# One block for the prologue and the fills, and the coverage check and most reciprocals moved into attention's last slots

### Which function is being tuned?

```python
# x (4, 1024, 256); 16 heads of 64; 8 experts
mod = (_silu(c) @ wmod).reshape(4, 6, 1, 256)
sa, ca, ga, sb, cb, gb = (mod[:, i] for i in range(6))
ga = (2 * (ga >= 0) - 1) * jnp.maximum(jnp.abs(ga), 0.25)       # gb in the same way
h = _layernorm(x) * (1 + ca) + sa
x = x + ga * attention(h, Wq, Wkv, Wout, b_out, pos_emb)
h = _layernorm(x) * (1 + cb) + sb
x = x + gb * mixture_of_experts(h, gate_w, gate_b, expert_w, expert_b)

# attention: CoPE positions, counted back from the end of the row
G = sigmoid(sim); P = minimum(reverse_cumsum(G), 63)
E = q @ pos_emb
sim = sim + (P - floor(P)) * E[ceil(P)] + (1 - (P - floor(P))) * E[floor(P)]
out = softmax(sim) @ v
```

### Which lines change?

- `prologue` and `near_fill` become one block. The modulation's weights come in two parts, and tokens of all four batches are loaded at once into buffers of attention and of the feed-forward weights. VectorE does the constants first, then statistics and normalising of each batch, and the gates of all batches last. The first batch's h is written straight into attention's buffer, and the weights of the first two pairs are loaded in this block.
- The first six projections use four banks in place of one, and the two remainders of a couple follow each other.
- The coverage check stands in the last slot of `near_attention`; the sums of the first three batches are loaded, inverted and stored there. `feed_forward` does this for the last batch only, behind its first loads.
- `fill` is part of the guarded `attention` block (which inverts the three batches' sums again if it runs).

```diff
@@ prologue, sync @@
+            load(0)
+            for i, cols in enumerate((slice(0, 2 * D), slice(2 * D, 6 * D))):
+                sp.dma_start(wm[:, :, cols], ...).then_inc(wm_loaded[i], 16)
+                load(1 + i)
+            load(3)
+            for half in range(2):
+                sp.dma_start(pos[half * DH:(half + 1) * DH, :], pos_emb).then_inc(pos_loaded, 16)
+            for n in range(2):
+                for which, (src, off) in enumerate(((Wq, 0), (Wkv, 0), (Wkv, H * DH))):
+                    sp.dma_start(m.wd[n][:, :, which, :], ...).then_inc(m.loaded[n], 16)
             for b in range(B):
                 sp.wait_ge(h_done, 4 * b + 4)
-                sp.dma_start(hT_d[b], hT[b % 2][:, :, :]).then_inc(stored[b % 2], 16)
+                for k in range(KC):
+                    sp.dma_start(hT_d[b][:, k, :], hT[b][k]).then_inc(stored, 16)
@@ prologue, tensor @@
+            pe.wait_ge(silu_done, 1)
+            pe.wait_ge(wm_loaded[0], 16)
+            modulation(pm, range(4))
+            pe.wait_ge(consts_made, 3)
+            turn(0)
+            pe.wait_ge(wm_loaded[1], 16)
+            modulation(pm_late, range(6, 10))
+            turn(1)
+            pe.wait_ge(silu_done, 2)
+            for b in range(B):
+                gate(b)
+                if b + 2 < B:
+                    turn(b + 2)
@@ prologue, vector (constants first) @@
+            statistics(0)
+            normalise(0)
...
+            for b in range(1, B):
+                statistics(b)
+                normalise(b)
...
+            for b in range(B):
+                gates(b)
@@ near_attention, tensor @@
         for i in range(6):
-            pe_project(pe, 0, 0, i, 0, 1, 0)
-            if i in SPLITS:
-                pe_remainder(pe, 0, i)
+            pe_project(pe, 0, 0, i, 0, 1, 0, banks[i % 4], i - 3)
+            if i % 4 == 1:
+                pe_remainder(pe, 0, i - 1, banks[0])
+                pe_remainder(pe, 0, i, banks[1])
...
+            if s == UB + 2:
+                pe.wait_ge(compared, 2)
+                pe.wait_ge(row_set, G)
+                pe.matmul(m.pM[0:1, 0:1], m.zmax[:, 0:1], consts["one"][:, :], start=True, stop=True).then_inc(counted, 1)
@@ near_attention, vector, behind the last slot @@
+        dve.tensor_scalar(m.top[:, :], consts["most"][:, :], WINDOW - 1 - CAP + 0.5, None, ALU.is_gt).then_inc(compared, 1)
+        dve.wait_ge(compared, 1)
+        dve.reduce_max(m.zmax[:, 0:1], m.top[:, :], AX).then_inc(compared, 1)
+        dve.wait_ge(sums_loaded, 16 * (B - 1))
+        for b in range(B - 1):
+            dve.reciprocal(batch_recip[:, b, :], batch_recip[:, b, :]).then_inc(recip_made, 1)
+        dve.wait_ge(counted, 1)
+        dve.tensor_copy(flag[0:1, 0:1], m.pM[0:1, 0:1]).then_inc(flagged, 1)
@@ near_attention, sync @@
-        load_tokens(sp, 0)
-        load_pair(sp, 0, 0)
-        load_pair(sp, 1, 1)
...
+            if s == UB:
+                sp.wait_ge(proj_mm, PJ * PAIRS)
+                sp.wait_ge(stored, 32 * PB * UP * (B - 1))
+                for b in range(B - 1):
+                    sp.dma_start(batch_recip[:, b, :], batch_sums(sums_d, b)).then_inc(sums_loaded, 16)
         run(sp, slot)
+        for b in range(B - 1):
+            sp.wait_ge(recip_made, b + 1)
+            sp.dma_start(batch_sums(recip_d, b), batch_recip[:, b, :]).then_inc(recip_stored, 16)
@@ feed_forward, sync @@
-            for b in range(B):
-                sp.dma_start(sums[:, b, :], batch_sums(sums_d, b)).then_inc(sums_loaded, 16)
             load(0, 0)
-            for b in range(B):
-                sp.wait_ge(recip_made, b + 1)
-                sp.dma_start(batch_sums(recip_d, b), sums[:, b, :]).then_inc(recip_stored[min(b, 1)], 16)
-            sp.wait_ge(recip_stored[0], 16)
             load_recips(0, 0)
+            sp.dma_start(sums[:, :], batch_sums(sums_d, B - 1)).then_inc(sums_loaded, 16)
             load(1, 1)
-            sp.wait_ge(recip_stored[1], 16 * (B - 1))
             load_recips(1, 1)
+            sp.wait_ge(recip_made, 1)
+            sp.dma_start(batch_sums(recip_d, B - 1), sums[:, :]).then_inc(recip_stored, 16)
+            sp.wait_ge(recip_stored, 16)
@@ the whole @@
-        prologue(nc, L0_attn_x, L0_c, L0_wmod, hT_d, w.gates, consts)
         with ExitStack() as inner:
             m = NearBuffers(nc, inner)
-            near_fill(nc, m, L0_attn_pos_emb, consts)
+            prologue(nc, L0_attn_x, L0_c, L0_wmod, L0_attn_Wq, L0_attn_Wkv, L0_attn_pos_emb, hT_d, m, w, consts)
...
-            coverage(nc, m, consts, flag)
...
-            fill(nc, m, L0_attn_pos_emb, consts, flag)
```

More of the change, by code:

```diff
@@ new lines, in prologue @@
+        wm = room[:, 0:KC * 6 * D].rearrange("p (k n) -> p k n", k=KC)
+        siluB = room[:, KC * 6 * D:KC * 6 * D + KC * B * 128].rearrange("p (k b n) -> p k b n", k=KC, b=B)
+        rows = lambda t: t.rearrange("p (t d) -> p t d", d=D)
+        xt = [rows(m.zs[0][:, :]), rows(m.zs[1][:, :]), rows(m.zs[3][:, :]),
+              rows(w.wo[:, :, :].rearrange("p a n -> p (a n)"))]
+        xn = rows(m.zs[2][:, :])
+        hT = [[m.hTb[:, k, :] for k in range(KC)]]
+        for b in range(1, B):
+            flat = xt[b].rearrange("p t d -> p (t d)")
+            hT.append([flat[:, k * N:(k + 1) * N] for k in range(KC)])
@@ new lines, in prologue @@
+        sgn, mag = m.T[:, 0:512], m.C[:, 0:512]
+        pos, diff, steps_i = m.pr[0][:, 0:PTS], m.pr[1][:, 0:PTS], m.T3[:, 0:WP]
+        pm, pm_late, pg = m.pO, m.pM, m.pT
+        pt = [m.pS[i // 2][:, i % 2 * 512:i % 2 * 512 + 512] for i in range(4)]
+        cT, en, silu = sb("cT", [128, KC, B]), sb("en", [128, KC, B]), sb("silu", [128, KC, B])
+        st, mv = sb("st", [128, 8, 6]), [sb(f"mv{i}", [128, 8, 2]) for i in range(2)]
+        rs = [sb(f"rs{i}", [128, 8]) for i in range(2)]
+        eps = sb("eps", [128, 1])
@@ new lines, in prologue @@
+        c_loaded, pos_loaded = sem("a_c_loaded"), sem("a_pos_loaded")
+        x_loaded = [sem(f"a_x_loaded{b}") for b in range(B)]
+        wm_loaded = [sem("a_wm_first"), sem("a_wm_rest")]
+        exp_done, silu_done, eps_set = sem("a_exp"), sem("a_silu"), sem("a_eps")
+        mod_done, modT_ready = sem("a_mod"), sem("a_modT")
+        chain, filled, counted, consts_made = sem("a_chain"), sem("a_filled"), sem("a_counted"), sem("a_consts")
+        std_done, var_done, norm_done = sem("a_std"), sem("a_var"), sem("a_norm")
@@ L98, in _ @@
             for b in range(B):
                 sp.wait_ge(h_done, 4 * b + 4)
-                sp.dma_start(hT_d[b], hT[b % 2][:, :, :]).then_inc(stored[b % 2], 16)
[L102 to L106, removed]
+                for k in range(KC):
+                    sp.dma_start(hT_d[b][:, k, :], hT[b][k]).then_inc(stored, 16)
+            sp.wait_ge(pos_loaded, 32)
@@ L134, in _, with modulation, gate @@
         def _(pe):
[L135 to L142, removed]
-            for b in range(B):
+            def modulation(into, chunks):
+                for ch in chunks:
+                    for k in range(KC):
+                        last = pe.matmul(into[:, ch * B:(ch + 1) * B], wm[:, k, ch * 128:(ch + 1) * 128], silu[:, k, :],
+                                         start=(k == 0), stop=(k == KC - 1))
+                last.then_inc(mod_done, 1)
+            def gate(b):
                 ge(pe, gate_used, b - 1)
@@ L168, in link, with fill, statistics @@
                 dve.wait_ge(chain, done[0])
-            link(dve.memset(eps[:, :], EPS))
+            def fill(ins):
+                ins.then_inc(filled, 1)
+            def statistics(b):
+                dve.wait_ge(x_loaded[b], 16)
+                for t in range(8):
+                    last = dve.bn_stats(st[:, t, :], xt[b][:, t, :])
+                link(last)
+                ge(dve, norm_done, b - 1)
+                for t in range(8):
+                    last = dve.bn_aggr(mv[b % 2][:, t, :], st[:, t, :])
+                last.then_inc(var_done, 1)
@@ new lines, in normalise @@
+            def normalise(b):
+                dve.wait_ge(std_done, b + 1)
+                dve.wait_ge(var_done, b + 1)
+                link(dve.reciprocal(rs[b % 2][:, :], rs[b % 2][:, :]))
+                ge(dve, tr_done, 4 * b)
+                for t in range(8):
+                    last = dve.tensor_scalar(xn[:, t, :], xt[b][:, t, :], mv[b % 2][:, t, 0:1], rs[b % 2][:, t:t + 1],
+                                             ALU.subtract, ALU.mult)
+                last.then_inc(norm_done, 1)
@@ new lines, in _ @@
+            dve.memset(eps[:, :], EPS).then_inc(eps_set, 1)
+            fill(dve.memset(consts["most"][:, :], 0.0))
+            for t in m.gates:
+                fill(dve.memset(last_col(t), -1000.0))
+            for t in m.fmax:
+                fill(dve.memset(t[:, 4:6], -LOWEST))
+            fill(dve.memset(last_col(m.wX), 2.0 ** 100))
+            fill(dve.memset(last_col(m.vX), -2.0 ** 100))
+            for p in range(2):
```

(121 more changed lines are left out.)

247 lines of the change are left out of this document (67 added, 180 removed).

### Where does the old version spend its time?

How to read it: one execution, slowest core, us unless ns; L and a number is a source line. 1 busy time by engine, 2 the same in 40 slices (tenths; PEclk the granted TensorE clock), 3 DMA queues, 4 the chain that set the end, 5 groups by cost and what they waited for, 6 DMA issues and landing times. The chain is left out here.

```text
span 3055.6 us, 47571 instructions
## 1 busy us (share of the span) xinstructions
PE 2883.6 (94%) x11826; PEld 1766.5 (58%) x11826; DVE 2644.1 (87%) x5184; ACT 2200.1 (72%) x4310; POOL 686.4 (22%) x1160
## 2 busy tenths in 40 slices
PE   4599999999999999999999999999999998499998
PEld 4356666666666666656666666666666664255554
DVE  5399999999999999999999999999999999166666
ACT  2378888888888888878888888888888887233332
POOL 0022222222222222222222222222222222133333
PEclk7799999999999999999999999999999999799999
DMA  3422222222222222222222222222222220344452
GB/s 131 110 55 54 54 54 54 55 68 54 55 54 55 54 54 55 68 56 55 54 55 54 55 54 68 54 54 54 54 54 54 49 49 8 74 105 111 106 105 61
DMA packets 183267, 193.21 MB, mean 63 GB/s; under 512 B 20696, under 2 KB 123232, under 8 KB 181984
## 3 DMA queue, kind: packets, MB, share of 16 engines
q1 hardware_dynamic: 181472, 186.12, 25.6%
q0 software_dynamic: 1536, 4.20, 0.4%
HBM read 63.89 MB, written 25.69 MB: 29 GB/s over the span
## 5 line engine op out<-in xcount | busy, mean ns | idle before, releaser
L381 PE MATMUL n_pO<-n_pr,n_va 128*65 128x512 f32 x2048 | 1053.7, 596 | 35.2 <-ACT n_oraw L474 21.5
L468 ACT ACTIVATE n_pr<-n_pT 128x512 f32<-128x512 f32 x1024 | 611.7, 597 | 155.5 <-PE n_pT L367 95.1
L483 POOL TENSOR_TENSOR n_wX<-n_T,n_C 128x184 f32<-128x184 f32 x512 | 282.1, 551 | 1740.3 <-DVE n_T L525 1337.1
L344 PE MATMUL n_pS<-n_ks,n_qs 128*128 128x512 f32 x2048 | 596.2, 413 | 19.2 <-DVE n_fmax L511 12.8
L363 PE MATMUL n_pT<-n_qs,n_ks 128*128 128x512 f32 x1024 | 514.7, 583 | 0.0
L542 DVE COPY_PREDICATED n_X<-n_T,n_X 128x720 f32<-128x720 uint8 (+2 forms) x384 | 418.3, 1089 | 18.1
L372 PEld LDWEIGHTS n_pT<-ident,n_zs 128*128 128x128 f32 x2048 | 256.4, 141 | 298.8 <-issue 277.9
L344 PEld LDWEIGHTS n_pS<-n_ks,n_qs 128*128 128x128 f32 x2048 | 364.3, 191 | 92.2 <-issue 25.4
L381 PEld LDWEIGHTS n_pO<-n_pr,n_va 128*65 128x65 f32 x2048 | 264.1, 136 | 227.5 <-issue 93.6
L542 DVE COPY_PREDICATED n_X<-n_high_bits,n_X 128x608 f32<-128x608 uint8 (+2 forms) x384 | 370.3, 964 | 7.8 <-DVE n_T L532 5.1
L459 ACT ACTIVATE n_zs<-n_zs,n_shift 128x512 f32<-128x512 f32 x512 | 353.4, 719 | 0.0
(11 more groups left out here) (138 smaller groups left out, 3878.8 us busy)
## 6 DMA issues: line engine op xcount, KB each, us to landing
n_ks<-n_hi SPq DMA_DIRECT2D x256, 128.0 KB, 2.4
n_ks<-n_lo SPq DMA_DIRECT2D x256, 128.0 KB, 2.4
n_qs<-n_hi SPq DMA_DIRECT2D x128, 128.0 KB, 2.4
n_qs<-n_lo SPq DMA_DIRECT2D x128, 128.0 KB, 2.4
attnT_scratch<-n_oraw SPq DMA_DIRECT2D x128, 128.0 KB
aT<-attnT_scratch SPq DMA_DIRECT2D x32, 512.0 KB, 4.4
rc<-recip_scratch SPq DMA_DIRECT2D x64, 256.0 KB, 8.9
n_wd<-in_L_attn_Wkv_dram SPq DMA_DIRECT2D x64, 128.0 KB, 2.4
```

What stands on the lines that cost most here:

```text
L344: last = pe.matmul(m.pS[(s * NB + t) % 2][:, half * 512:half * 512 + 512], m.qs[pp][h][:, part * IW + t * 128:part * IW + (t + 1) * 128], ...
L381: pe.matmul(m.pO[0:DH + 1, 0:IW], m.va[pp][:, c, h, :], m.pr[c % RING][:, 0:IW], start=(c == 0), stop=(c == CHUNKS - 1)).then_inc(pv_done, 1)
L468: act.activation(m.pr[c % RING][:, 0:IW], m.pT[c % 2][:, 0:IW], ACT.Exp).then_inc(exp_done, 1)
L483: gp.tensor_tensor(wX[:, t, 0:W], T[:, t, :], C[:, t, 0:W], ALU.subtract).then_inc(w_made, 1)
```

### How fast was the old version?

| what | value |
|---|---|
| median time | 3057.47 us |
| profiled execution: time, span | 3057.24 us, 3055.6 us |
| busy share PE, DVE, ACT, POOL | 94%, 87%, 72%, 22% |
| granted clock, span 0:20, 20:60, 60:100, 100:125 us | 1.00, 0.74, 0.56, 0.70 |
| PE busy in 60:100 and in 2600:2640 us | 12.88 of 40 us, 10.74 of 40 us |
| first statistics on DVE start | 20.78 us |
| last statistics / variance on DVE in the prologue | 2.71 us / 0.64 us |
| one placement of q or k, issue on the queue | 0.60 us, one each 0.64 us |
| DVE idle ahead of the coverage check | 18.40 us |
| first reciprocals' load issued, last sums' store ahead of it | 2630.65 us, 2627.84 + 2.77 us |

### What happened to the run time?

Faster: a run takes 1.6% less time than it did.

The changed kernel takes 3007.34 us (median of 4 runs, 3003.64 to 3012.74) against 3057.66 us before (4 runs, 3056.57 to 3058.26): a ratio of 0.9836, 95% interval 0.9821 to 0.9851, or 50.3 us less. The profiled execution after took 3008.42 us, with a span of 3006.6 us.

The account below looks back on a forecast made before the run. Where the change acts, latency was taken to bind the kernel, not an engine. 33 us to the first projection, 2.5 to the first scores, 4.5 and 9 in the tail sum to 49 us: 3008 us, range 2996 to 3021.

Parts of the forecast that it names:

- the tail: From attention's end to the feed-forward part's first scaling: 4.5 us for check and guarded block, 9 us for reciprocals.
- the head: From the kernel's start to attention's first scores: 33 us up to the first projection, 2.5 us more from there.
- Statistics would start near 8 us, and the batches' chain on VectorE would pass that on: Prologue: statistics start near 8 us, when first tokens land, instead of 20.8 behind the whole modulation; VectorE's batches follow.
- Four batches near 37 us, gates near 53, the first projection near 54.5: Prologue: batches at about 7 us each, then position steps and four gate groups; first projection at 54.5 instead of 87.5.
- Four banks would bring 2.5 us on the way to the first scores: From first projection to first scores, 35.8 us before: four banks let the products overlap, 2.5 us less.
- the 16 placements of k: Ahead of the first scores: placements issued one per 0.64 us, claimed to stay as they were.
- 4.5 us for the check and a guarded block, 9 us for the reciprocals: Tail: 3 us off flag-to-first-load plus 1.5 ahead; 9 off first load to scaling, sums and reciprocals moving into attention's tail.
- The feed-forward part would keep its length: Feed-forward part behind its opening: bound by TensorE, so its length stays unchanged.
- Attention would keep its pace: Attention between head and tail: the sum counted no change; only the counter-case had its period disturbed by 0.5%.

### Why was the prediction right in its total, and where its terms were off?

I had forecast 3008 us, from a sum of 49 us; it is 3007.34 us by the median, and 49.0 us by the two spans. The total is right with the help of terms that were off on both sides, and that they cancel is luck. By the traces two terms were too small, by 2.6 us (up to the first projection) and 5.2 us (from there to the first scores); two were too large, by 1.7 and 3.0 us (the tail); and attention and the feed-forward part, put at no change, lost 1.6 and 1.5 us.

**The main cause of the outcome is the head, above all the time up to attention's first scores.** They come 43.3 us earlier, at 80.0 us instead of 123.3; with the tail alone undone the kernel took 3013.9 us, 43.3 us below the kernel before. The tail adds 6.5 us by the medians; by the traces it shortens the way from attention's last copy to the first scaling from 31.9 to 23.2 us. What runs between the head and the tail keeps its pace: from the first scores to attention's last copy it was 2487.3 us before and 2488.9 us after.

**Statistics would start near 8 us, and the batches' chain on VectorE would pass that on.** Right: 8.4 us against 20.8. With the whole modulation put ahead of the statistics again, they started 14.3 us later, the first projection came 14.0 us later and the kernel took 3020.5 us, 13.2 more than the changed one.

**Four batches near 37 us, gates near 53, the first projection near 54.5.** The mechanism was right: the last normalising ended at 36.9 us, the last gate at 51.4 us, the projection started at 51.9 us in place of 87.5. The gain was 35.6 us, where I had put 33. Its parts by the two traces are 12.4 us of earlier start, 2.6 us of shorter walk of VectorE over the four batches (45.6 to 43.0 us, the gates included), and 20.6 us between VectorE's last work on the batches and the projection (21.1 us before, 0.5 after). Two runs take this last part apart. With the fills and the weights' loads behind the prologue again, the projection came 7.9 us later and the kernel took 3016.3 us. With each batch's gates put ahead of its normalising, TensorE's projection came 9.0 us behind VectorE's last normalising, where it comes 0.5 us behind the last gate in the changed kernel, because the last batch's transposes, copies and store are no longer hidden beneath the gates; in all that order cost 16.4 us (3023.7 us), the rest being VectorE's waits for gate products. So the two runs account for 7.9 and 8.5 of the 20.6 us, as far as they may be added: each was measured with all else in place. No run took the other 4 us apart. The traces show 3.0 us of them at the start of attention: before, the projection came 6.4 us behind attention's first load, which was that of h, 1 MB, and the weights behind it landed a median 4.8 us after their issue. With the weights alone left to load it came 3.4 us behind their first issue, and they landed after 2.4 us.

**Four banks would bring 2.5 us on the way to the first scores. This step failed**: the way became 7.7 us shorter (35.8 to 28.1 us). With one bank alone put back it was 35.5 us again, and the kernel took 3016.1 us, 8.7 us more. My sum counted the overlap and nothing for the clock. With four banks TensorE was busy 7.1 of the first 8 us and was granted its full 2.4 GHz from 58 to 67 us. With one bank it was busy 5.9 of the first 8 us and was granted the full clock from 62 to 65 us only; from 66 to 78 us it had 1.2 GHz (as the kernel before had for 20 us from its first projection on), so that k's first product took 3.78 us instead of 1.88. By an estimate from the durations of the products at either clock, some 5 of the 7.4 us that one bank costs are the clock and 2 to 3 the overlap, which is near the 2.5 of the forecast; no run separates the two. The Trainium skill, page "TensorE: Matmul & The Clock Gate", section "What's actually happening", puts it so: "the default state is throttled, and activity releases the throttle". The two traces agree: the clock rose earlier and stayed up longer where TensorE stopped less, and with one bank it fell again after TensorE had been busy only 0.6 us of the 2 from 62 to 64. That the 16 placements of k would stay was right: 0.64 us apart in both, from k's remainder to the scores 12.6 us in both (110.67 to 123.31, and 67.42 to 80.04).

**4.5 us for the check and a guarded block, 9 us for the reciprocals. Both sizes were too large**: 2.8 us and 6.0 us. From the feed-forward part's first load to its first scaling it was 20.5 us before, and I took half of that to be the sums and their reciprocals. What stood ahead of the decisive load was 8.6 us and became 1.95, which is 6.6 us; the load itself took 11.9 us before and 12.5 after, and it had been the larger half all along. With the second tile's loads held back until the first tile's had landed it took 10.9 us: 1.6 us of it came from sharing the transfer engines. The Trainium skill, page "DMA: Bandwidth & Descriptors", section "Rules for kernel authors", advises to issue a transfer early and to wait on its semaphore late. The trace agrees where it is followed: three batches' reciprocals were stored from 2559.6 us on, beneath attention's last unit, and nothing waited for them. But the load that reads them still starts only behind attention's end.

**The feed-forward part would keep its length.** Off by 1.5 us: from the first scaling to the end it was 413.1 us before and 414.5 after. Its first output product took 6.68 us after, 5.48 before, the second 5.84 and 5.00, with a granted clock of 0.57 in the 10 us from the first scaling on (0.69 before) and 0.66 in the next 10 (0.83 before). TensorE had not been idle longer ahead of them (25.7 us against 30.4), so I can't say why the clock rose later. With the tail alone undone the length was 413.2 us, and with the second tile's loads held back 413.4 us; in the four others that open the part as the changed kernel does it was 413.9 to 414.6 us. So the loss goes with the new opening, and with the second tile's loads in it. That the clock makes it is not shown: with the tail undone the granted clock was low as well, 0.65 and 0.66.

**Attention would keep its pace.** It took 1.6 us longer than before. In the changed kernel and the six of the experiments this stretch was 2487.1 to 2490.6 us, although their code in it is the same up to the last slots, and I found no cause for the scatter.

### What carries over to other kernels?

- Where a stage is a chain of small steps ahead of steady work, write down which engine's sum of work ends it and put what nobody waits for (here the gates) last on that engine: it then covers the transposes, copies and stores of the real result, and fills and first loads go into the engine's idle time at the start.
- A short overlap can be worth more than the idle time it removes: if it lets TensorE work with fewer stops, the granted clock can rise as well. Here it rose 4 us earlier and stayed up 9 us instead of 3, and a product took half as long in that time.
- For a start that waits on a transfer, take apart the time ahead of the issue from the time from issue to landing. Only the first part goes away by moving the work ahead of it.

### What did the runs show of the hardware that was not expected?

- The load of one tile's reciprocals, two transfers of 256 KB each, spread over 64 partitions in pieces of 512 bytes, let the scaling that waits for it start 10.9 us after its issue with no second tile beside it and 12.5 us with one; 512 KB of attention output took a median of 5.3 us in the same stretch. The load of the last batch's sums, 64 KB, issued behind it took 11.2 us in the changed kernel, 9.5 us with the second tile held back, and a median of 2.5 us in the kernel before, where it was issued first:

```profile
aT<-attnT_scratch SPq DMA_DIRECT2D x3, 512.0 KB, 5.3
rc<-recip_scratch SPq DMA_DIRECT2D x5, 256.0 KB, 9.9
...
sums<-sums_scratch SPq DMA_DIRECT2D x1, 64.0 KB, 11.2
```

  These are the transfers of the kernel after between 2575 and 2605 us: output<-input, count, size, median from issue to landing.
- The block of the coverage check and the block of the guarded fills, whose work was skipped, together cost only 2.8 us of the path, by the time from attention's last copy to the next load (11.48 us with them, 8.73 without).
